# Moving one GpSimd sum and one mask, and putting two lagging matmul groups first, in a staged graph-network kernel

**Trace summary.** The page is one execution under the profiler, slowest core; times in us unless marked ns, Lnnn a source line. Parts: engine busy times, 40 slices in busy tenths (PEclk is TensorE's granted clock), DMA queues, the critical chain, the costliest instruction groups (busy, mean ns, idle before and its releaser), DMA issues.

```text
span 2608.4 us, 48209 instructions
## 1 busy us (share of the span) xinstructions
PE 2417.1 (93%) x16007; PEld 1706.0 (65%) x16104; DVE 2100.3 (81%) x7192; ACT 2030.3 (78%) x4202; POOL 1689.3 (65%) x1617
## 2 busy tenths in 40 slices
PE   2799999999999999999999999999999999999972
PEld 2476766776677766777667766777667776677651
DVE  3777898788987888788887889878888889888753
ACT  2577778888878878888878888788888888788763
POOL 2356676666766677666766677676766667666762
PEclk9999999999999999999999999999999999999985
DMA  5111221122211222112311222211321122111211
GB/s 173 36 25 25 61 62 32 31 54 69 58 25 38 49 70 57 33 38 57 74 33 37 42 69 63 32 37 42 77 53 38 32 59 78 33 38 33 58 29 40
DMA packets 299273, 129.89 MB, mean 50 GB/s; under 512 B 210960, under 2 KB 297744, under 8 KB 299024
## 3 DMA queue, kind: packets, MB, share of 16 engines
q1 hardware_dynamic: 299024, 126.81, 20.5%
HBM read 59.66 MB, written 16.78 MB: 29 GB/s over the span
## 4 chain that ended last, share of the span: by engine, by line
PE 74%; DVE 11%; ACT 7%; POOL 4%; issue 2%; SPq 1%; DMA 1%; another core or an unknown queue 0%; POOLq 0%; DVEq 0%; ACTq 0%
PE psY L473 31%; PE psH L459 28%; DVE nhl L699 5%; PE psG L438 4%; PE psG L459 4%; PE psT L425 2%; PE psT L432 2%; DVE glo L715 1%; PE psT L533 1%; ACT rr L573 1%; ACT ghi L595 1%; PE psG L533 1%; ACT psH L595 1%; DVE pts L862 1%; PE psH L409 1%
## 5 line engine op out<-in xcount | busy, mean ns | idle before, releaser
L473 PE MATMUL psY<-w2h,ghi 128*128 128x256 f16 x3072 | 838.7, 273 | 7.1 <-DVE rr L725 4.2
L473 PE MATMUL psY<-w2l,ghi 128*128 128x256 f16 x3072 | 838.4, 273 | 0.0
L473 PE MATMUL psY<-w2h,glo 128*128 128x256 f16 x3072 | 838.2, 273 | 0.0
L595 ACT ACTIVATE ghi<-psH,b1col 128x512 f16<-128x512 f32 x672 | 464.9, 692 | 320.8 <-PE psH L459 309.4
L715 DVE TENSOR_TENSOR glo<-psH,ghi 128x512 f16<-128x512 f32 x672 | 457.7, 682 | 244.4 <-ACT psH L595 244.2
L459 PE MATMUL psH<-hth,w1h 128*128 128x512 f16 x1344 | 511.9, 381 | 9.8 <-DMA htl<-nhl 5.8
L459 PE MATMUL psH<-hth,w1l 128*128 128x512 f16 x1344 | 512.1, 381 | 0.0
L459 PE MATMUL psH<-htl,w1h 128*128 128x512 f16 x1344 | 512.0, 381 | 0.0
L595 ACT ACTIVATE psH<-psH,b1col 128x512 f32<-128x512 f32 x672 | 446.2, 664 | 0.0
L473 PEld LDWEIGHTS psY<-w2h,ghi 128*128 128x128 f16 x3072 | 301.1, 98 | 102.9 <-DVE glo L715 7.8
L473 PEld LDWEIGHTS psY<-w2l,ghi 128*128 128x128 f16 x3072 | 301.0, 98 | 95.5 <-issue 1.1
(11 more groups left out here) (107 smaller groups left out, 4880.6 us busy)
## 6 DMA issues: line engine op xcount, KB each, us to landing
xin<-in_x_dram SPq DMA_DIRECT2D x32, 512.0 KB, 3.7
x<-in_x_dram SPq DMA_DIRECT2D x32, 512.0 KB, 4.7
out_dram<-ob SPq DMA_DIRECT2D x32, 512.0 KB, 2.9
adjin<-in_adj_dram SPq DMA_DIRECT2D x32, 256.0 KB, 3.9
adj<-in_adj_dram SPq DMA_DIRECT2D x32, 256.0 KB, 3.1
glo<-in_L_gnn_W_dram SPq DMA_DIRECT2D x3, 1024.0 KB, 4.9
ghi<-in_L_gnn_W_dram SPq DMA_DIRECT2D x3, 1024.0 KB, 5.1
hth<-nhl SPq DMA_TRANSPOSE x96, 3.2
```

The lines of the kernel that those rows point to most:

```text
L473: last = pe.matmul(psY[b // 2][:, b % 2 * D:(b % 2 + 1) * D], g[:, c, b * P:(b + 1) * P], w[:, l, c, :], start=(c == 0 and n == 0 and b % ...
L595: last = act.activation(dst, bank[:], ACT.Gelu, bias=b1col[:, layer(k), m:m + 1], scale=1.0 / WSCALE)
```

**Starting point.**

- median of 3 runs: 2606.74 us (2606.63 to 2608.85)
- profiled execution: 2610.49 us, span 2608.4 us
- mean granted TensorE clock: 0.981
- TensorE busy: 2417.1 us (93%)
- VectorE busy: 2100.3 us (81%)
- ScalarE busy: 2030.3 us (78%)
- GpSimd busy: 1689.3 us (65%)
- TensorE waiting for the L0 mask (L425 <- L797): 44.7 us, 17 times
- one `ffn2` group, 12 matmuls, 1024.32 to 1025.63 us: 1.3 us

**Reference program.**

```python
h = relu(layernorm(x));  x = x + L0(h, adj)
h = relu(layernorm(x));  x = x + L1(h, adj)

# L0: three layers
mask = adj + eye > 0
scores = leaky_relu(x @ w_i [:, :, None] + x @ w_j [:, None, :] + b, 0.2)
attn = softmax(where(mask, scores, -inf))
h = layernorm(x + attn @ x, g1, beta1)
x = layernorm(h + gelu(h @ W1 + b1) @ W2 + b2, g2, beta2)   # 256 -> 1024 -> 256

# L1: one attention layer
e = leaky_relu(f1 + f2^T, 0.2);  attn = softmax(where(adj == 0, -1e9, e))
return elu(attn @ graph_input)
```

**Patch.** In `window` of TensorE, two of the previous stage's `ffn2` groups (MF - 3 and MF - 2) stand ahead of `ffn1` of step 0, where one stood; the second had its place behind `ffn1` of step 1. On VectorE the mask follows the eight dots of step 0 directly, ahead of L1's scores and of the `glo` difference. On GpSimd the sum into `x1` moves from the end of window k-1 to window k, behind `kcol` and a wait for the mask; and the product with `g2` stands ahead of the input's `inverse_std`.

```diff
 # TensorE
                     if step == 0 and has(it, k - 1):
                         ffn2(it, k - 1, MF - LAG2)
+                        ffn2(it, k - 1, MF - LAG2 + 1)
...
-                    if 0 < step < LAG2 and has(it, k - 1):
+                    if 1 < step < LAG2 and has(it, k - 1):
                         ffn2(it, k - 1, MF - LAG2 + step)
 # VectorE
-                    if step == 0 and l1 and phase == 2:
-                        dve.wait_ge(l_kink, group(it, q, 1, 1))
-                        scores_and_max(lrl, lv, lnmax).then_inc(l_max, 1)
-                    if step == 1 and has(it, k + 2) and layer(k + 2) == 0:
+                    if step == 0 and has(it, k + 2) and layer(k + 2) == 0:
                         g = (k + 2) // PER * SLOTS + (k + 2) % PER
                         dve.wait_ge(adj_in, group(it, g, 16, 16))
                         dve.tensor_tensor(mask0[g % SLOTS][:], ...
+                    if step == 0 and l1 and phase == 2:
+                        dve.wait_ge(l_kink, group(it, q, 1, 1))
+                        scores_and_max(lrl, lv, lnmax).then_inc(l_max, 1)
 # GpSimd
+                if has(it, k - 2) and layer(k - 2) == L - 1:
+                    s = (k - 2) % SLOTS
+                    if has(it, k + 2):
+                        pool.wait_ge(mask0_ok, group(it, (k + 2) // PER * SLOTS + (k + 2) % PER, 1, 1))
+                    pool.wait_ge(x_ok, stage(it, k - 2, 2, 1))
+                    pool.wait_ge(x1_ok, group(it, (k - 2) // PER * SLOTS + s, 1, 1))
+                    pool.tensor_tensor(x1[s][:], x1[s][:], rr[:], ALU.add).then_inc(x_ok, 1)
                 if has(it, k + 1):
                     pool.wait_ge(probs, stage(it, k + 1, 1, 1))
...
+                if has(it, k - 1):
+                    l, s = layer(k - 1), (k - 1) % SLOTS
+                    pool.wait_ge(n2_ok, stage(it, k - 1, 1, 1))
+                    pool.tensor_tensor(rr[:] if l == L - 1 else xs[s][:], rr[:], ...
                 if has(it, k + 4) and layer(k + 4) == 0:
                     ... inverse_std(mv0, ln0, p_small, lambda j: group(it, g, 4, j))
-                if has(it, k - 1):
-                    ... the same product, and
-                    if l == L - 1:
-                        pool.wait_ge(x_ok, stage(it, k - 1, 2, 1))
-                        g = (k - 1) // PER * SLOTS + s
-                        pool.wait_ge(x1_ok, group(it, g, 1, 1))
-                        pool.tensor_tensor(x1[s][:], x1[s][:], rr[:], ALU.add).then_inc(x_ok, 1)
```

More of the change, by code:

```diff
@@ L984, in window @@
                     inverse_std(mv3, ln3, l_small, lambda j: group(it, q, 4, j))
+                if has(it, k - 1):
+                    l, s = layer(k - 1), (k - 1) % SLOTS
+                    pool.wait_ge(n2_ok, stage(it, k - 1, 1, 1))
+                    pool.tensor_tensor(rr[:] if l == L - 1 else xs[s][:], rr[:],
+                                       rows[:, l, 2:3, :].broadcast_to((P, GB, D)), ALU.mult).then_inc(x_ok, 1)
                 if has(it, k + 4) and layer(k + 4) == 0:
```

**Effect.** Faster: a run takes 0.79% less time than it did.

The changed kernel takes 2587.11 us (median of 4 runs, 2586.49 to 2588.06), the kernel before 2607.76 us beside it: a ratio of 0.9921, with a 95% interval of 0.9904 to 0.9938. That is 20.65 us less, where 39 us were forecast. The profiled execution took 2586.92 us, its span is 2584.8 us.

What follows compares the result with a forecast made beforehand. The prediction took TensorE, busy 93% of the span, to bound the steady part. From 2607 us it took 47 us of mask waits and added 8 us for the later gelu 0: 2568 us, range 2557 to 2588 us.

Steps and rivals of the forecast that it cites:

- the mask waits go: TensorE ahead of the score matmuls, four stages preparing a new group's first layer: all four waits, 6.8 us a turn, vanish.
- the mask's place: VectorE: making the mask ahead of the glo difference brings it 0.6 us earlier.
- The collision: VectorE dots of 0.42 us take 1.58 and 2.57 us while GpSimd's sum into x1 runs, losing about 3.4 us.
- 47 us forecast: TensorE's waits for the mask: 6.8 us saved in each of 7 turns with both a mask and a sum.
- the sum ahead of GpSimd's normalisation steps costs nothing: GpSimd: the 2.4 us sum delays small normalisation steps, whose result is needed only after score maximum and residual; counted as nothing.
- the price of the later gelu 0: ScalarE and VectorE get gelu 0 later in every stage; estimated 0.1 us over 96 stages, near 8 us lost.
- most of the 1.3 us is absorbed by later waits: Each stage's first first-layer group starts 1.3 us later; later waits hide most, except where TensorE closely follows the fourth glo.

**Why the prediction was right in its direction and too high in its gain.**

**The main cause of the measured outcome is a sum of two effects that a run each has shown.** Moving GpSimd's sum and product away from VectorE's dots, with the mask made earlier, is worth 59 us: with all of the change but TensorE's new order the kernel took 2549.72 us against 2608.47 us. TensorE's new order gives 37 us of it back: with it, the changed kernel takes 2587.11 us. On its own in the kernel before, that order made it 27.5 us slower (2635.93 us).

**That the mask waits go was right.** The prediction had 6.8 us a turn of TensorE waiting for the mask, from dots that GpSimd's sum holds up. In the changed kernel no such wait is left in a turn, the dots take 0.42 us, and the sum alone moved makes the kernel 42.8 us faster, the mask alone only 9.4 us, and the mask's place another 4 to 6 us once the sum is moved. The collision was the cause, the mask's place a small part.

**Its size was too small: 47 us forecast, 59 us measured.** The 6.8 us were read in one turn; over the seven turns with both a mask and a sum these waits add up to 43.7 us. Two things were not in the forecast. Around the mask waits TensorE's clock fell for a moment six times, which the prediction did not look at; that is some 8 us (an estimate, below). And the short waits for `pts`, for the residual and for `glo` in the same windows shrank by 0.6 us a turn (2.3 to 1.7 us), 4 us in seven turns. With the 43.7 us these make 56; some 3 us are not accounted for. The prediction also put both slow dots down to the sum; the first of them (1.58 us) meets the product with `g2` that runs ahead of the sum, and moving that product is worth 10 of the 59 us (2560.12 us without that, 2549.72 us with it). That such dots slow down for both is plain in the kernel before: of its 58 dots over 0.6 us, 28 start inside the sum and 28 inside the product.

**That the sum ahead of GpSimd's normalisation steps costs nothing was right.** With TensorE's old order and the sum there, TensorE waits 1.1 us in 300 us, and for none of what those steps feed more than it did before.

**The step that failed is the price of the later gelu 0: 8 us forecast, 37 us measured.** The prediction said that most of the 1.3 us is absorbed by later waits, and put 0.1 us on each of 96 stages (which is 9.6 us and not 8). It was sized from one wait of VectorE, 0.64 us, ahead of the first `glo`, without following what comes behind it. In a window of phase 1, the one in which VectorE also has dots of the second network, VectorE has 0.54 us of waiting between the first `glo` and the fourth (for `rl`, ScalarE's part of the leaky ReLU); the late gelu 0 takes that and leaves 0.7 us. Another 0.26 us comes from a collision of the same kind as that of the dots: VectorE's difference `nhl`, which makes the low half of the next feed-forward's input, is pushed into a GpSimd product and takes 1.45 us, not 1.19. So the fourth `glo` comes 0.9 us later, which TensorE had reached with little to spare, and it stands 0.6 us in three windows of a turn. The rest lies in the windows that are k = 9, 10, 11 and 0 modulo 12, around the start of a new group's first layer. At the border of windows 9 and 10 TensorE waits 0.3 us for the sixth `glo` and 1.4 us for the seventh, which the second of the two groups needs; window 9 grows by 1.4 us, and there the same `nhl` takes 2.11 us in the mean, where it took 1.55. In window 11 ScalarE carries two norms, and the wait for the residual grows to 1.7 us. In one turn the gaps between TensorE's matmuls that are over 0.3 us, worked out from their starts, add up to 6.0 us, against 1.7 us with the old order; the turns differ by 5.2 us, so 0.9 us of it lies in smaller gaps that I have not followed.

**The price is higher once the mask waits are gone.** In the kernel before the new order costs 3.4 us a turn in the windows without a mask and next to nothing in the four with one (107.3 us together, against 107.2), where TensorE stood for the mask anyway. With the sum, the product and the mask moved it costs 1.8 us a turn in those four too (100.1 us against 98.3). That makes up the difference between 27.5 and 37 us: the two halves of the change are not independent.

With the second group directly behind the first first-layer group, the stalls are gone and the kernel takes 2554.05 us, although the aggregation stays as late as in the changed kernel. That rules out the late aggregation as the main cause; of the 37 us it can carry the remaining 4.3 at most. How the cost divides between the late gelu 0 and the early need of the seventh `glo` is open: the phase 1 stalls (0.6 us, three a turn) belong to the first by the chain above, the stalls at the border of windows 9 and 10 to both together.

The time fell inside the range of 2557 to 2588 us, at its end, and the gain was about half of the forecast: an underrated gain of 12 us and an underrated loss of 29 us partly cancelled. There is luck in that: with the 47 us of gain and the loss as measured, the sum would have been 2607 - 47 + 37 = 2597 us, outside the range.

**What to carry to other kernels.**

Moving a matmul group ahead of the one that feeds the longest chain of the other engines is not free although TensorE's work up to the next wait is the same: ask which engine behind it has the least slack, and follow that chain to where TensorE meets it again, in every kind of stage. Before lagging work is put first, try it directly behind the first feeding group: here that won back 33 of the 37 us. And when an instruction takes many times its usual duration, look for everything that the neighbouring engine runs in that time, not only the longest overlap: here there were two operations, and both had to be moved. A later start elsewhere can make such a meeting anew, as it did for `nhl`.

**What the runs showed of the hardware.**

**VectorE's dot stands while GpSimd works on SBUF.** A dot of two SBUF operands takes 0.42 us by itself, 2.57 us when it starts 0.13 us behind a GpSimd sum of 2.42 us, and 2.15 us when it starts 0.48 us behind a GpSimd product of 2.35 us: in both cases it ends shortly after the GpSimd operation. In the kernel before, no dot that started inside one of these operations, more than 0.3 us before its end, took less than 0.9 us. An elementwise difference of two SBUF operands took 1.45 us, not 1.19, when it started 0.37 us before the end of a GpSimd product. A `glo` difference, with one operand in PSUM, took 0.68 us inside such a product (VectorE from 1249.19, GpSimd from 1248.74 for 2.36 us). The Trainium skill, page "SBUF — State Buffer", section "Who interferes with whom", says that a VectorE instruction with two SBUF inputs contends with a GpSimd instruction that reads SBUF, that one with at most one SBUF input, outside the 2-port modes, does not, and that the contention is an exclusive lock on the shared ports. The traces agree: the dots and the difference stand until the GpSimd operation is done, and `glo` does not.

**A wait of 2.9 us cost more than itself.** In the kernel before, the granted clock around the longest mask wait (the columns are the stretch, its length, the busy time of TensorE, its weight loads, VectorE, ScalarE and GpSimd with counts, then the clock, the DMA share and GB/s):

```profile
1254.40:1257.20 2.80, 0.00 (x0) 0.00 (x0) 2.80 (x13) 0.00 (x0) 0.95 (x3) 1.00 0.43 152
1257.20:1259.20 2.00, 1.88 (x8) 1.09 (x10) 1.85 (x9) 1.06 (x4) 0.05 (x2) 0.72 0.31 86
1259.20:1262.60 3.40, 3.40 (x18) 2.01 (x17) 1.96 (x11) 2.05 (x4) 3.32 (x3) 0.67 0.57 183
1262.60:1264.60 2.00, 2.00 (x12) 1.34 (x10) 2.00 (x5) 1.99 (x8) 0.22 (x1) 1.00 0.03 8
```

TensorE ran nothing for 2.8 us; behind it the granted clock is 0.72 and 0.67 over two stretches, a mix of its two levels, 1.2 and 2.4 GHz, and then full again. The window with this dip took 28.43 us, the same window of a later turn, with the same wait but with the clock at 1.00 throughout, 26.53 us: up to 1.9 us a time. By the clock in these rows TensorE itself lost 0.28 x 2.0 + 0.33 x 3.4 = 1.7 us of that. Such a dip came six times in the steady part of the kernel before, in five of its seven turns with mask waits; by the lengths of the windows that is some 8 us (1.4, 1.4, 1.9 and 1.7 us in four windows, 1.2 us in a fifth, one not seen apart). In the steady part it came not once in any kernel with the sum moved. The Trainium skill, page "TensorE: Matmul & The Clock Gate", section "What's actually happening", calls the low level the idle state, which activity releases; the trace agrees in that the dip follows an idle stretch and ends while TensorE is busy. Why two turns with the same waits had none is not shown by a run here.
